# The routed expert tiles take their first matrix as weights from a fixed buffer that VectorE fills

## The edit

VectorE copies both matrices of a tile's expert, 128 x 1,024 f32 that lie side by side, from the place that the register names to one of four fixed buffers; the address register is now loaded by VectorE. tile_up takes four 128x128 pieces of the buffer as weights and the turned tile as the moving operand, so that its result is already turned: VectorE's copy of it and tile_hid are gone, and Gelu reads tile_up's result. tile_down reads the second matrix from the buffer. The list is the same up to the routing; behind that it is new.

```diff
-XB, HB, UB, RB, YB = 6, 6, 6, 7, 8
+XB, HB, WB, RB, YB = 6, 6, 4, 7, 8
...
-        up_rows = [keys[:, k * FF:(k + 1) * FF] for k in range(UB)]
+        tile_w = [keys[:, k * 2 * FF:(k + 1) * 2 * FF] for k in range(WB)]
...
                         nc.tensor.transpose(bank[:, 0:P], x_rows[t % RB][:, 0:D],
                                             ident).then_inc(ring.filled(step), 1)
-                        if t == 0:
-                            pe.wait_ge(offsets_done, 1)
-                        first = W_PLACE["up_e0"]
-                        at_expert[t] = pe.value_load(offset_i[0:1, t:t + 1], min_val=first,
-                                                     max_val=first + 2 * FF * (NE - 1))
                     elif kind == "tile_up":
                         t = step[1]
 
                         ring.wait_read(pe, ("tile_turn", t))
+                        pe.wait_ge(weights_fetched, t + 1)
                         bank = ring.take(pe, step)
-                        nc.tensor.matmul(bank[:, 0:FF], xT[t % XB], w_sb[:, ds(at_expert[t], FF)], start=True,
-                                         stop=True).then_inc(ring.filled(step), 1)
-                    elif kind == "tile_hid":
+                        for f in range(FF // P):
+                            i = nc.tensor.matmul(bank[:, f * P:(f + 1) * P], tile_w[t % WB][:, f * P:(f + 1) * P],
+                                                 xT[t % XB], start=True, stop=True)
+                        i.then_inc(ring.filled(step), 1)
+                    elif kind == "tile_down":
                         t = step[1]
 
                         ring.wait_read(pe, ("tile_up", t))
                         bank = ring.take(pe, step)
                         for f in range(FF // P):
-                            i = nc.tensor.transpose(bank[:, f * P:(f + 1) * P], up_rows[t % UB][:, f * P:(f + 1) * P],
-                                                    ident)
-                        i.then_inc(ring.filled(step), 1)
-                    elif kind == "tile_down":
-                        t = step[1]
-
-                        ring.wait_read(pe, ("tile_hid", t))
-                        bank = ring.take(pe, step)
-                        for f in range(FF // P):
                             i = nc.tensor.matmul(bank[:, 0:D], hid_tile(t)[:, f, :],
-                                                 w_sb[:, ds(at_expert[t] + (FF + f * D), D)], start=f == 0,
+                                                 tile_w[t % WB][:, FF + f * D:FF + (f + 1) * D], start=f == 0,
                                                  stop=f == FF // P - 1)
...
-                    elif kind == "tile_up":
+                    elif kind == "tile_fetch":
                         t = step[1]
-                        if t >= UB:
-
-                            ring.wait_filled(dve, ("tile_hid", t - UB))
-                        else:
-                            dve.wait_ge(scores_done, NU * 7 + 2 * NG)
-                        bank = ring.wait_filled(dve, step)
-                        nc.vector.tensor_copy(up_rows[t % UB], bank[:, 0:FF]).then_inc(ring.read(step), 1)
+                        if t == 0:
+                            dve.wait_ge(scores_done, NU * 8)
+                            dve.wait_ge(part_in[4], 4 * 16)
+                            dve.wait_ge(part_in[5], 4 * 16)
+                            dve.wait_ge(offsets_done, 1)
+                        if t >= WB:
+
+                            ring.wait_filled(dve, ("tile_down", t - WB))
+                        first = W_PLACE["up_e0"]
+                        at = dve.value_load(offset_i[0:1, t:t + 1], min_val=first, max_val=first + 2 * FF * (NE - 1))
+                        nc.vector.tensor_copy(tile_w[t % WB], w_sb[:, ds(at, 2 * FF)]).then_inc(weights_fetched, 1)
```

The new list, from the first fetch to the end of the tiles (the middle repeats with t counted up):

```diff
+tile_fetch:0 tile_fetch:1 tile_fetch:2 tile_fetch:3 expert_down:2.3 expert_down:3.3 gate_bias:2 expert_up:4.3
+gates_turn:3 add_bias:2 expert_down:4.3 gate_bias:3 add_bias:3 tile_turn:0 tile_turn:1 tile_up:0 tile_turn:2 tile_up:1
+tile_turn:3 tile_up:2 tile_down:0 tile_fetch:4 tile_turn:4 give:0 gate_bias:4 add_bias:4 tile_up:3 tile_down:1
+tile_fetch:5 tile_turn:5 give:1 tile_up:4 tile_down:2 tile_fetch:6 tile_turn:6 give:2 tile_up:5 tile_down:3
...
+give:15 tile_up:18 tile_down:16 give:16 tile_down:17 give:17 tile_down:18 give:18 gate_bias:5 add_bias:5 expert_up:5.3
+gate_bias:6 expert_down:5.3 add_bias:6 expert_up:6.3 gate_bias:7 expert_down:6.3 add_bias:7 expert_up:7.3
+expert_down:7.3 mix:0 mix:1 mix:2
```

More of the change, by code:

```diff
@@ L107 @@
 ORDER = """
[L108 to L156, removed]
+warm:22 input_turn:0 rows:0 rows:1 zero_rows:0 first_q:0.0 q:0.0 k:0.0 lengths:0.0 zero_rows:3 first_q:0.1 zero_rows:1
@@ new lines @@
+zero_rows:2 max:0.0 max:0.1 shift:0.0 input_turn:1 q:0.1 scores:0.0 k:0.1 lengths:0.1 rows:2 input_turn:2 exp:0.0
+shift:0.1 first_q:0.2 key_masks max:0.2 max:0.3 v:0.0 shift:0.2 shift:0.3 warm:15 q:0.2 k:0.2 scores:0.1 input_turn:3
+exp:0.1 turn:0.0 turn:0.1 exp:0.2 lengths:0.2 recip:0.0 scale:0.0 pv:0.0 recip:0.1 scale:0.1 pv:0.1 v:0.2 add:0.1
+add:0.0 stats:0.0 ctx_stats:0 max:0.4 max:0.5 shift:0.4 first_q:0.3 back_turn:0.0 rstd:0.0 norm:0.0 shift:0.5 exp:0.3
+back_turn:0.1 k:0.3 res:0.0 scores:0.2 rstd:0.1 q:0.3 turn:0.2 v:0.1 turn:0.3 pv:0.2 lengths:0.3 recip:0.2 exp:0.4
@@ new lines @@
+ctx_mask:0 recip:0.3 scale:0.2 scale:0.3 add:0.3 add:0.2 back_turn:0.2 stats:0.1 ctx_mask:1 max:0.6 max:0.7 shift:0.6
+first_q:1.0 pv:0.3 norm_turn:0.0 shift:0.7 back_turn:0.3 scores:0.3 norm:0.1 exp:0.5 turn:0.4 rows:3 res:0.1 q:1.0
+turn:0.5 ctx_turn:1.0 pv:0.4 exp:0.6 recip:0.4 pv:0.5 back_turn:0.4 v:1.0 back_turn:0.5 k:1.0 scale:0.4 ctx_mask:2
+add:0.4 recip:0.5 v:0.3 scale:0.5 lengths:1.0 add:0.5 stats:0.2 turn:0.6 norm_turn:0.1 ctx_mask:3 max:1.0 max:1.1
+shift:1.0 scores:1.0 exp:0.7 q:1.1 turn:0.7 recip:0.6 shift:1.1 ctx_turn:1.1 recip:0.7 pv:0.6 rstd:0.2 scale:0.6
@@ new lines @@
+pv:0.7 back_turn:0.6 exp:1.0 k:1.1 add:0.6 back_turn:0.7 turn:1.0 scale:0.7 first_q:1.1 lengths:1.1 pv:1.0
+back_turn:1.0 add:0.7 stats:0.3 norm:0.2 recip:1.0 scale:1.0 res:0.2 rstd:0.3 exp:1.1 norm:0.3 ctx_mask:4 ctx_mask:5
+res:0.3 scores:1.1 v:1.1 turn:1.1 max:1.2 max:1.3 shift:1.2 norm_turn:0.3 norm_turn:0.2 exp:1.2 pv:1.1 q:1.2 add:1.0
+ctx_turn:1.2 turn:1.2 shift:1.3 first_q:1.2 ctx_mask:6 k:1.2 recip:1.1 back_turn:1.1 weights:1 rstd:1.0 scale:1.1
+lengths:1.2 pv:1.2 ctx_turn:3.0 back_turn:1.2 scores:1.2 recip:1.2 exp:1.3 turn:1.3 ctx_turn:1.3 add:1.1 stats:1.0
@@ new lines @@
+scale:1.2 v:1.2 ctx_mask:7 max:1.4 pv:1.3 norm:1.0 k:1.3 exp:1.4 back_turn:1.3 q:1.3 add:1.2 norm_turn:1.0 turn:1.4
+max:1.5 ffn_up:0.0 shift:1.4 recip:1.3 scale:1.3 add:1.3 stats:1.1 first_q:1.3 shift:1.5 lengths:1.3 pv:1.4
+ffn_down:0.0 ffn_down:0.1 back_turn:1.4 recip:1.4 stats:2.0 scores:1.3 exp:1.5 scale:1.4 max:1.6 max:1.7 shift:1.6
+shift:1.7 recip:1.5 turn:1.5 norm_turn:1.1 pv:1.5 ctx_turn:3.1 norm_turn:2.0 ffn_up:0.1 scale:1.5 exp:1.6
+back_turn:1.5 add:1.5 qk:2.0 ffn_down:0.2 ffn_down:0.3 rstd:1.1 scores:2.0 weights:2 turn:1.6 exp:1.7 stats:2.1 v:1.3
@@ new lines @@
+add:1.4 stats:1.2 max:2.0 max:2.1 exp:2.0 shift:2.0 v:2.0 norm_turn:1.2 turn:1.7 shift:2.1 ffn_up:0.2 ffn_down:0.4
+ffn_down:0.5 norm_turn:2.1 pv:1.6 stats:2.2 pv:1.7 recip:1.6 ctx_turn:3.3 exp:2.1 scale:1.6 add:1.6 back_turn:1.6
+qk:2.1 recip:1.7 scale:1.7 add:1.7 stats:1.3 sums:2.0 res:1.0 max:2.2 max:2.3 recip:2.0 back_turn:1.7 scores:2.1
+shift:2.2 turn:2.0 scale:2.0 turn:2.1 sums:2.1 norm_turn:1.3 pv:2.0 ctx_turn:3.2 norm_turn:2.2 ffn_up:0.3 recip:2.1
+scale:2.1 out_turn:2.0 pv:2.1 ffn_down:0.6 exp:2.2 v:2.1 shift:2.3 qk:2.2 ffn_down:0.7 scores:2.2 exp:2.3 turn:2.2
@@ new lines @@
+exp:2.4 residual:2.0 norm_turn:2.3 pv:2.2 out_turn:2.1 turn:2.3 stats:2.3 sums:2.2 max:2.4 turn:2.4 recip:2.2
+shift:2.4 pv:2.3 add:2.0 max:2.5 scale:2.2 sums:2.3 recip:2.3 scale:2.3 sums:2.4 v:2.2 residual:2.1 out_turn:2.2
+add:2.1 shift:2.5 stats:3.0 qk:2.3 exp:2.5 rows:4 scores:2.3 turn:2.5 norm_turn:3.0 sums:2.5 recip:2.4 max:2.6 max:2.7
+residual:2.2 shift:2.6 add:2.2 norm:1.1 qk:3.0 out_turn:2.3 pv:2.4 shift:2.7 pv:2.5 weights:3 exp:2.6 residual:2.3
+scale:2.4 sums:2.6 scores:3.0 places add:2.3 exp:2.7 turn:2.6 stats:3.1 out_turn:2.4 recip:2.5 scale:2.5 sums:2.7
@@ new lines @@
+max:3.0 rstd:2.0 max:3.1 v:2.3 turn:2.7 pv:2.6 exp:3.0 norm_turn:3.1 recip:2.6 shift:3.0 residual:2.4 scale:2.6
+norm:2.0 shift:3.1 add:2.4 qk:3.1 out_turn:2.5 pv:2.7 residual:2.5 scores:3.1 turn:3.0 recip:2.7 scale:2.7 add:2.5
+res:1.1 sums:3.0 ctx_stats:1 stats:3.2 max:3.2 recip:3.0 v:3.0 out_turn:2.6 rows:5 exp:3.1 max:3.3 exp:3.2 pv:3.0
+shift:3.2 norm_turn:3.2 residual:2.6 turn:3.1 rows:6 scale:3.0 rows:7 add:2.6 turn:3.2 qk:3.2 res:2.0 out_turn:2.7
+pv:3.1 residual:2.7 scores:3.2 exp:3.3 sums:3.1 turn:3.3 shift:3.3 sums:3.2 add:2.7 recip:3.1 recip:3.2 stats:3.3
@@ new lines @@
```

(103 more changed lines are left out.)

28 lines of the change are left out of this document (26 added, 2 removed).

## The computation

```python
h = _ln(x, ln_g, ln_b)
logits = h @ rw.T + rb
vals, idx = jax.lax.top_k(logits, K)          # K = 2 of E = 8
gates = jax.nn.softmax(vals, axis=-1)
hf = h.reshape(N, D)                          # D = 128, DFF = 512
h1 = jax.nn.gelu(jnp.einsum('nd,efd->enf', hf, fc1_w) + fc1_b[:, None, :], approximate=False)
eo = jnp.einsum('enf,edf->end', h1, fc2_w) + fc2_b[:, None, :]
gathered = eo[idx_f, jnp.arange(N)[:, None], :]
mixed = (gathered * gates_f[..., None]).sum(axis=1).reshape(x.shape)
return x + mixed
```

## Baseline

| | |
|---|---|
| time, median of 3 | 586.36 us (586.2 to 586.76) |
| profiled execution: time, span of its slowest core (core 0) | 589.14 us, 587.3 us |
| spans of the eight cores | 579.3 to 587.3 us |
| busy over the span | PE 536.1, DVE 435.3, ACT 336.5, POOL 245.9 us |
| first tile_turn waits for its rows until | 518.1 us |
| last tile_down's work ends | about 570.3 us |
| 518.1 to 570.3 us, busy | PE 50.08, DVE 26.75, ACT 29.32, POOL 16.27 us |
| 570.3 to 587.3 us, busy | PE 11.86, DVE 6.37, ACT 5.33 us |
| the 19 VectorE copies of tile_up's result | 13.1 us together |
| the 76 Gelus of the tiles on ScalarE | 21.6 us together |

### Profiler output for the unedited kernel

How to read it: one execution, slowest core, us unless ns; L and a number is a source line. 1 busy time by engine, 2 the same in 40 slices (tenths; PEclk the granted TensorE clock), 3 DMA queues, 4 the chain that set the end, 5 groups by cost and what they waited for, 6 DMA issues and landing times. The chain is left out here.

```text
span 587.3 us, 18827 instructions; the slowest of 8 cores (579.3 to 587.3 us)
## 1 busy us (share of the span) xinstructions
PE 536.1 (91%) x7449; PEld 413.5 (70%) x7456; DVE 435.3 (74%) x1081; ACT 336.5 (57%) x703; POOL 245.9 (42%) x354
## 2 busy tenths in 40 slices
...
GB/s 151 141 128 146 11 29 92 2 3 2 2 2 64 2 2 2 3 2 2 2 2 8 138 74 42 100 25 3 2 3 2 3 3 20 34 38 56 51 28 100
DMA packets 12230, 22.33 MB, mean 38 GB/s; under 512 B 2616, under 2 KB 9152, under 8 KB 11440
## 3 DMA queue, kind: packets, MB, share of 16 engines
...
## 5 line engine op out<-in xcount | busy, mean ns | idle before, releaser
L1697 POOL TENSOR_SCALAR rstd<-stat 128x2 f32<-128x2 f32 x52 | 11.8, 228 | 218.9 <-DVE stat L1274 218.2
L1144 ACT ACTIVATE pT<-work 128x512 f32<-128x512 f32 x128 | 69.1, 597 | 54.0 <-PE work L864 53.3
L1409 DVE TENSOR_REDUCE top<-sc 128x16 f32<-128x1024 f32 x64 | 76.4, 1217 | 8.8 <-PE sc L842 5.7
L1422 DVE TENSOR_TENSOR probs<-sc,top 128x1024 f32<-128x1024 f32 x64 | 77.4, 1215 | 3.4 <-PE work L864 2.9
L1135 ACT ACTIVATE probs<-probs 128x1024 f32<-128x1024 f32 x64 | 66.9, 1055 | 13.0 <-DVE probs L1422 12.6
L864 PE MATMUL work<-const,probs 128*128 128x128 f32 x512 | 68.7, 279 | 4.6 <-ACT probs L1135 4.2
L1721 POOL TENSOR_SCALAR rows_out<-raw,stat,rstd 128x128 f32<-128x128 f32 x88 | 70.2, 807 | 2.4
L864 PEld LDWEIGHTS work<-const,probs 128*128 128x128 f32 x512 | 56.9, 142 | 11.9 <-ACT probs L1135 6.5
L757 PE MATMUL work<-hT,w_sb 128*128 128x256 f32 x192 | 48.2, 383 | 0.0
L1325 DVE TENSOR_SCALAR keys<-work,col 128x256 f32<-128x256 f32 x64 | 30.7, 483 | 22.9 <-PE work L757 22.8
L931 PE MATMUL work<-w_sb,attT 128*128 128x128 f32 x320 | 46.0, 283 | 0.8 <-DVE att L1455 0.3
...
...
## 6 DMA issues: line engine op xcount, KB each, us to landing
...
```

What stands on the lines that cost most here:

```text
L1144: nc.scalar.activation(pT[:, u % 2, 4 * half:4 * half + 4, :], bank, ACT.Copy)\
L1409: nc.vector.tensor_reduce(top[:, u % 2, :].rearrange("p (g j) -> p g j", g=RG), shift_operands(u)[0], X_AXIS, ALU.max).then_inc(max_done, 1)
L1422: nc.vector.tensor_tensor(probs4, S4, top4, ALU.subtract).then_inc(scores_read, 1)
```

## Timing with the edit

Change in run time: -1.2%.

The changed kernel takes 578.22 us (median) against 586.36. Run against run the ratio is 0.9883 (95% interval 0.9861 to 0.9904), that is 5.6 to 8.2 us less; one of its five timed executions stood at 636 us, with the four cores of one die at a clock of 0.85, and is left out of that ratio. The profiled execution took 577.48 us, the span of its slowest core (core 3) is 575.7 us, and the eight spans lie between 572.9 and 575.7 us.

The account below looks back on a forecast made before the run. TensorE was taken to bound the tiles before, VectorE slightly after: a period near 2.1 us, about 40 us plus some 3.5, makes 43.5 instead of 52 us. With 8 us saved, the forecast was 578.5 us, range 574.5 to 584.0.

Parts of the forecast that it names:

- 7.8 us net off TensorE: TensorE in the tiles: turning back goes, upper product 0.89 us, so 1.89 instead of 2.30 us a tile, 7.8 us less.
- the period of a tile: Tile stage: VectorE needs about 2.0 to 2.2 us, slightly more than TensorE, so near 2.1 us, about 40 us for the tiles.
- slow start, a gate product and the last Gelu: Tile stage besides its periods: put at some 3.5 us, for 43.5 instead of 52 us.
- the copy of the two matrices: VectorE in each tile: 19 copies of double the width replace copies of 13.1 us, each put at 0.7 to 0.86 us.
- the gating and small operations with their waits: VectorE's other work in each tile: put at 0.72 us, plus the waits between linked instructions.
- the register load: VectorE in each tile: the load it takes over, put at up to 0.4 us.
- the sign: Whole kernel, faster or slower: chances 0.87 faster, 0.06 within 0.2%, 0.07 slower.
- The row it was compared with: VectorE row used to size the copy: 1,024 elements from PSUM take 1.22 us.
- the dense work behind the tiles: Dense experts after the last tile: held to be nearly the same as before.
- the register load that left TensorE: TensorE in the tiles: gaps of up to 0.34 us behind a turn go, perhaps another 1 us.
- The four first fetches: VectorE before the tiles: they lie in a stretch where TensorE waits for the rows anyway.
- The way to a slower kernel that the prediction named: VectorE in the tiles: copy at 1.22 us, chained with load and gating, 2.9 us a tile, about 592 us; slower 0.07.

## Review

### Why the prediction was nearly exact in the time and wrong in two of its terms

The measured 578.22 us lie 0.3 us from the forecast of 578.5, but two terms missed by about 4 us each and cancelled. That the time agrees so closely is luck; the direction and the main cause are not.

**The main cause of the gain.** The kernel is faster because TensorE no longer turns the first product of each routed tile back, 0.44 us a tile. The prediction held that TensorE bounds the tile stage and that dropping this takes 7.8 us net off TensorE. That is shown: with four transposes a tile put back on TensorE and nothing else changed, the kernel took 586.02 us, the time before the change, and the tile stage (from the first turn of a tile to the last lower product, mean of the eight cores) grew from 39.9 to 47.4 us. The new order of the list without the new data path took 586.9 us (ratio 1.0021, interval 1.0001 to 1.0041) and explains none of the gain.

**First miss: the period of a tile.** The prediction put VectorE at 2.0 to 2.2 us a tile, slightly above TensorE's 1.89, and so the period (the time from one tile to the next) at 2.1 and the stage at 43.5 us: 40 us of periods and 3.5 us of slow start, a gate product and the last Gelu. The period is 1.90 us and the stage 39.9 us, about 3.6 us less; 19 periods make 36.1 us of it and the rest 3.8. That VectorE is as heavily loaded as TensorE was right: with each fetch copied twice the kernel took 590.65 us, and an upper product started 0.10 us after the end of the second copy. The mis-sized term is the copy of the two matrices: it was put at 0.7 to 0.86 us, but the next operation starts 0.61 us after it starts, though its own record is 0.694 us long. That is 0.1 to 0.25 us a tile. The other terms held: the gating and small operations with their waits were put at some 0.92 us and take 0.35 and 0.57, and the register load was put at up to 0.4 and takes 0.37.

That the copy would be well under the 1.22 us that other VectorE operations take for 1,024 elements carried the sign. The row it was compared with is no copy but a subtraction of two operands, and its length need not be PSUM's doing: a reduction of 1,024 elements takes 1.217 us from PSUM and 1.210 us from SBUF in these traces. The comparison of like with like is the copy that the change removed: 512 f32 from PSUM took 0.691 us, and 1,024 f32 within SBUF take 0.694 us, twice the width in the same time. The Trainium skill, "VectorE: DVE Perf Modes", section "The perf-mode tier table", gives an f32 copy within SBUF twice the basic rate and, under "Why PSUM operands drop a tier", only the basic rate to f32 with a PSUM operand. The trace agrees.

**Second miss: what stands behind the tiles.** The prediction said that the dense work behind the tiles is nearly the same, and put nothing for it. TensorE's part is indeed nearly the same (13.35 us before, 13.9 after), but the time from TensorE's end to the end of the kernel doubled, from 3.6 to 7.1 us. The new list has mix, six adds of 0.42 us that bring in the routed results, behind the last dense product instead of between the last ones, though the results they add had landed some 6 us before. With mix moved ahead of the last dense expert and nothing else changed the kernel took 573.88 us and that stretch 2.9 us. The line of the new list with `mix:0 mix:1 mix:2` at its very end was there to be read; the prediction priced TensorE's queue and not what VectorE and the stores do last.

**Smaller terms.** The tile stage fell by 11.8 us. Putting the turns back returned 7.5 of them, and the new list with the old data path saved 2.5, by fewer gaps and by fewer restarts of an upper product behind a gap (1.12 against 0.86 us in the trace before). The other 1.8 us were not taken apart; they hold the register load that left TensorE, whose gaps were put at 1 us. About 0.8 of the 11.8 us is, by estimate, the clock at the first tiles, which fell on fewer cores after the change than before: on the cores where it did not fall the stage shrank by 11.0 us. The four first fetches took 2.9 us of VectorE. They were expected where TensorE waits for the rows, and ran well ahead of it (core 3: from 500.8 to 503.8 us, the wait ends at 514.9) while TensorE worked on dense experts. The first turn of a tile came 0.6 us earlier than before, so they cost little; but with the new list and no fetches it came another 1.4 us earlier, and the kernels with fetches lie 0.9 us apart, so that up to a microsecond is not excluded. The way to a slower kernel that the prediction named, a copy of 1.22 us in one chain with the gating and 2.9 us a tile, did not occur; with each copy made twice a tile took 2.67 to 2.75 us and the kernel 590.65 us.
